# Three PSUM banks in one ring for attention scores, turned maxima and turned outputs, two for all other products, with moved places in the written-out order, on one Trainium2 core

**Trace summary.** The page is one execution under the profiler, slowest core; times in us unless marked ns, Lnnn a source line. Parts: engine busy times, 40 slices in busy tenths (PEclk is TensorE's granted clock), DMA queues, the critical chain, the costliest instruction groups (busy, mean ns, idle before and its releaser), DMA issues. The chain is left out here.

```text
span 1462.8 us, 18236 instructions
## 1 busy us (share of the span) xinstructions
PE 1280.2 (88%) x5674; PEld 572.1 (39%) x5674; DVE 894.3 (61%) x2046; ACT 665.4 (45%) x1245; POOL 526.5 (36%) x735
## 2 busy tenths in 40 slices
PE   4798989989998999998988988987889789489996
PEld 2232422433343234543533533542333255255553
DVE  4798778788886775475475475477676333023332
ACT  2255455565545555465455465454555531012222
POOL 5433241163223212243243253244232203716655
PEclk8699999999999999999999999998999899789998
DMA  7742422425312133222221222325331009514330
GB/s 242 225 131 80 130 66 73 121 61 174 122 45 66 59 88 101 66 80 59 76 70 59 78 68 58 87 62 113 88 102 23 16 15 306 184 40 58 52 46 9
DMA packets 113200, 131.66 MB, mean 90 GB/s; under 512 B 16966, under 2 KB 93254, under 8 KB 112851
## 3 DMA queue, kind: packets, MB, share of 16 engines
q1 hardware_dynamic: 102835, 119.91, 27.9%
q0 software_dynamic: 10272, 10.58, 4.3%
HBM read 83.38 MB, written 48.53 MB: 90 GB/s over the span
## 5 line engine op out<-in xcount | busy, mean ns | idle before, releaser
L1251 DVE TENSOR_REDUCE Mx<-bank 128x1 f32<-128x512 f32 x512 | 340.9, 686 | 251.6 <-PE bank L993 249.9
L889 ACT ACTIVATE prob<-bank 128x512 f32<-128x512 f32 x576 | 333.9, 596 | 297.4 <-PE bank L1019 293.6
L993 PE MATMUL bank<-KS,QS 96*128 96x512 bf16 x768 | 300.7, 393 | 39.6 <-DVE Mx L1251 16.1
L1019 PE MATMUL bank<-QS,KS 99*128 99x512 bf16 x768 | 297.0, 388 | 39.5 <-DMA QS<-MR 12.8
L1032 PE MATMUL bank<-prob,V 128*17 128x512 f32 x1536 | 209.0, 617 | 0.7 <-ACT prob L889 0.7
L889 ACT ACTIVATE prob<-prob 128x512 f32<-128x512 f32 x192 | 120.9, 630 | 154.2 <-DVE prob L1262 153.4
L1019 PEld LDWEIGHTS bank<-QS,KS 99*128 99x128 bf16 x768 | 74.9, 98 | 236.0 <-ACT prob L889 110.7
L993 PEld LDWEIGHTS bank<-KS,QS 96*128 96x128 bf16 x768 | 75.8, 99 | 185.6 <-DVE Mx L1248 53.6
L734 POOL TENSOR_SCALAR MR<-neg 16x128 bf16<-16x128 f32 x48 | 13.8, 288 | 266.7 <-ACT neg L864 266.5
L1545 POOL DMA_INDIRECT out<-yt,home x48 | 75.2, 1567 | 82.8 <-ACT yt L1569 40.7
L1248 DVE CUSTOM_DVE_ANT_0 bank<-bank,ff_h 128x512 f32<-128x512 f32 x128 | 88.0, 696 | 25.8 <-PE bank L993 25.4
(11 more groups left out here) (176 smaller groups left out, 1839.1 us busy)
## 6 DMA issues: line engine op xcount, KB each, us to landing
stack_scr<-parts SPq DMA_DIRECT2D x48, 384.0 KB, 2.6
QS<-stack_scr SPq DMA_DIRECT2D x48, 384.0 KB, 4.4
KS<-stack_scr SPq DMA_DIRECT2D x48, 384.0 KB, 5.1
stack_scr<-parts SPq DMA_DIRECT2D x48, 256.0 KB, 3.0
w_gu<-in_gate_up SPq DMA_DIRECT2D x16, 512.0 KB
stack_scr<-parts SPq DMA_DIRECT2D x48, 128.0 KB, 3.0
cT<-in_ctxT SPq DMA_DIRECT2D x8, 512.0 KB
w_dn<-in_down SPq DMA_DIRECT2D x16, 256.0 KB
```

The costliest lines, as they stand in the source:

```text
L889: act.activation(prob[:, u % NP_, j, :], src, ACT.Exp, scale=CAST).then_inc(exp_done, 1)
L993: pe.matmul(bankS[i % NS][:, :], QS[0:STACK, h, qt * P:(qt + 1) * P], KS[0:STACK, h, :], start=True, stop=True).then_inc(s_full, 1)
L1019: pe.matmul(bankT[e % NT][:, :], KS[0:ROWS, h, kt * P:(kt + 1) * P], QS[0:ROWS, h, :], start=not on_pe, stop=True).then_inc(t_full, 1)
L1251: dve.tensor_reduce(dst, b, AX.X, ALU.max).then_inc(s_read, 1)
```

**Starting point.**

| | us |
|---|---|
| three runs shown, median | 1468.95 |
| three runs shown, lowest to highest | 1464.65 to 1472.97 |
| the profiled execution, its own time | 1464.59 |
| its span from first to last instruction | 1462.8 |
| TensorE busy | 1280.2 (88% of the span) |
| VectorE busy | 894.3 (61%) |
| ScalarE busy | 665.4 (45%) |
| GpSimd busy | 526.5 (36%) |

**Computes.**

```
x = x + L0_xattn(layernorm(x), ctx, ...)      # masked self-attention, cross attention, ReLU feed-forward 256-1024-256, layer norms between
x = x + L0_ffn(layernorm(x))                  # row-wise int8 quantisation, product with int8 weights
x = x + L1_xattn(layernorm(x), ctx, ctx)      # cross attention
x = x + L1_ffn(layernorm(x))                  # top-2 of 16 experts plus a shared expert (512 wide)

scores = q @ k.T / sqrt(16) (+ mask * -1e9)
attn   = softmax(scores)                      # needs the maximum of each row
out    = attn @ v
```

**Change tried.** The score banks become three (NS = 3) and the other products' banks two (NM = 2). The turned maxima and the turned outputs leave bankM and take a turn in the score ring: `IN_BANK_S` lists all scores, `max` and `oT` in program order, `SLOT` is an operation's place in that list, and its bank is that place modulo three. `score_bank` makes TensorE wait for the reader of whatever stood three places before: VectorE's maximum, ScalarE's negation (`neg_ready`) or VectorE's division (`merged`). In the list `merge` now follows `oT` at once (before: two tiles later) and `minus` follows `max` at once (before: two tiles into the next step). Many places move by quarters of a step up to a step. In the first steps the one-rows of KS are sent early, the mask of sequence 1, its projections and its mask arithmetic come later, the residual of sequence 0 moves from step 2 to step 14, and the later weights from step 11 to step 18. In the last stream's end the third gate and up products stand ahead of the logits.

```diff
-NS, NT, NM = 2, 2, 3
+NS, NT, NM = 3, 2, 2
...
-                put(late, s, *halves("turn", p, 0), *halves("hT", p, 0), *halves("res", p, 0))
+                put(late, s, *halves("turn", p, 0), *halves("hT", p, 0))
+                place(14, *halves("res", p, 0), apart=3)
...
-                place(s + 3.5, *halves("res", p, 0), apart=2)
+                place(s + (8 if p < 2 else 3.5), *halves("res", p, 0), apart=2)
...
-                    column(s + 4.25 + 1.5 * i, n, what, m)
-                place(s - 4 if p < 2 else max(s - 4, BEGIN[p - 2, NG - 1] + 5), ("mask", p, 0))
-                place(s + 1.5, *quarters("fill", p, 0), apart=3)
+                    column(s + (6.25 + 1.25 * i if p < 2 else 4.25 + 1.5 * i), n, what, m)
+                place(s + -1.4 if p < 2 else max(s - 4, BEGIN[p - 2, NG - 1] + 5), ("mask", p, 0))
+                place(s + (6 if p < 2 else 1.5), *quarters("fill", p, 0), apart=3)
...
-            place(e + 4.25, ("logits", p))
-            place(e + 4.5, ("top", p))
-            place(e + 5, ("rank", p))
-            place(e + 5.25, ("route", p))
+            r = e + (5 if n < NB - 1 else 4.5)
+            place(r, ("logits", p))
+            place(r + 0.25, ("top", p))
+            place(r + 0.75, ("rank", p))
+            place(r + 1, ("route", p))
...
-                    place(e + 6.5 + t, ("dispatch", p, t))
+                    place(r + 2 + t, ("dispatch", p, t))
...
-                for m, step in enumerate((1, 2.25, 4.5, 5.5)):
+                for m, step in enumerate((1.5, 2.5, 3.75, 5.5)):
                     place(e + step, ("gate", 0, m), ("up", 0, m))
...
-    put(late, START[0] + 3, ("weights", 0))
+    put(early, 2, ("ones", 0))
+    put(late, START[0] + 10, ("weights", 0))
...
                 order += [("tiles", u, j)]
-                if j == 1 and max_group(u - 1) is not None:
-                    order += [("minus", max_group(u - 1))]
                 if j == 1 and out_group(u) is not None:
-                    order += [("oT", out_group(u))]
-                if j == 3 and out_group(u) is not None:
-                    order += [("merge", out_group(u))]
+                    order += [("oT", out_group(u)), ("merge", out_group(u))]
...
         if max_group(u) is not None:
-            order += [("max", max_group(u))]
+            order += [("max", max_group(u)), ("minus", max_group(u))]
...
+IN_BANK_S = [(kind, (at[0] + LEAD) * HG + at[1]) if kind == "tiles" else (kind, at[0]) for kind, *at in ORDER
+             if kind in ("max", "oT") or kind == "tiles" and at[0] + LEAD < ALL]
+SLOT = {name: i for i, name in enumerate(IN_BANK_S)}
...
+                def score_bank(*name):
+
+                    slot = SLOT[name]
+                    if slot >= NS:
+                        kind, i = IN_BANK_S[slot - NS]
+                        if kind == "tiles":
+                            pe.wait_ge(s_read, i + 1)
+                        elif kind == "max":
+                            pe.wait_ge(neg_ready, i + 1)
+                        else:
+                            pe.wait_ge(merged, i + 1)
+                    return bankS[slot % NS][:, :]
...
-                    if i >= NS:
-                        pe.wait_ge(s_read, i - NS + 1)
+                    m = score_bank("tiles", i)
...
-                    m = bank_free(("max", i))
+                    m = score_bank("max", i)
...
-                    m = bank_free(("oT", i))
+                    m = score_bank("oT", i)
```

More of the change, by code:

```diff
@@ L123, in turned @@
     def turned(step, p, i):
-        place(step, *halves("turn", p, i), apart=1)
-        place(step + 0.25, *halves("hT", p, i), apart=1)
+        apart = 2 if i == 5 or (p, i) == (B - 1, 1) else 1
+        place(step, *halves("turn", p, i), apart=apart)
+        place(step + 0.25, *halves("hT", p, i), apart=apart)
     def attended(e, n, i):
         p = n % B
-        place(e - 0.5, *halves("attT", n), apart=1)
-        place(e - 0.25, *halves("aT", n), apart=1)
+        apart = 2 if n < 2 else 1
+        place(e - 0.5, *halves("attT", n), apart=apart)
+        place(e - 0.25, *halves("aT", n), apart=apart)
         if n < MIXED:
@@ L186, in batch_order @@
             place(e + 3.75, *halves("affine", p, a), apart=1)
-            turned(e + 5.25, p, a)
+            turned(e + (5.75 if a == 2 or p == B - 1 else 5.25), p, a)
             place(e + 5.75, *halves("res", p, a), apart=1)
@@ L190, in batch_order @@
             column(first - 8.75, n, "k", 0)
-            column(first - TIGHT.get(n, 6.75), n, "q", 0)
+            column(first - TIGHT.get(n, 6.75 if a == 1 else 6.5), n, "q", 0)
             column(begin[2] - 9.75, n, "k", 1, 1.5)
@@ L211, in batch_order @@
                     place(f + step, ("norm", p, t))
-                place(f + 14.25, *halves("stats", p, 4), apart=1)
-                place(f + 15.25, *quarters("apply", p, 4), apart=1)
+                place(f + 14.5, *halves("stats", p, 4), apart=2)
+                place(f + 15.5, *quarters("apply", p, 4), apart=1)
                 place(f + 16.5, ("amax", p))
@@ L303, in jobs_made @@
         return [(kind, *at[0:2])] if not any(at[2:]) else []
-    if kind in ("max", "oT"):
-        return [(kind, *at)]
     return []
@@ L337, in jobs_read @@
         return "dve", [("up", *at)]
-    if kind == "minus":
-        return "act", [("max", *at)]
-    if kind == "merge":
-        return "dve", [("oT", *at)]
     return "dve", []
 ORDER = batch_order()
+IN_BANK_S = [(kind, (at[0] + LEAD) * HG + at[1]) if kind == "tiles" else (kind, at[0]) for kind, *at in ORDER
+             if kind in ("max", "oT") or kind == "tiles" and at[0] + LEAD < ALL]
+SLOT = {name: i for i, name in enumerate(IN_BANK_S)}
 JOB = {name: j for j, name in enumerate(job for op in ORDER for job in jobs_done(*op))}
@@ L488, in build @@
         s_read = sem("s_read")
+        max_full = sem("max_full")
+        out_full = sem("out_full")
+        merged = sem("merged")
+        neg_ready = sem("neg_ready")
         t_full = sem("t_full")
@@ L728, in minus @@
                 def minus(i):
-                    read_done(pool, ("max", i))
+                    pool.wait_ge(neg_ready, i + 1)
                     if i >= 2:
@@ L1242, in maximum @@
                     if v % HG == 0 and qt == 0 and k >= 2:
-                        dve.wait_ge(m_full, JOB[("max", k - 2)] + 1)
+                        dve.wait_ge(max_full, k - 1)
                     dst = Mx[:, k % 2, v % HG, qt:qt + 1]
-                    b = bankS[i % NS][:, :]
+                    b = bankS[SLOT["tiles", i] % NS][:, :]
                     if n < B:
@@ L1279, in merge @@
                                             ALU.mult)
-                    left(ins, ("oT", i))
+                    ins.then_inc(merged, 1)
                 def add(kind, at, src, dst, half):
```

37 lines of the change are left out of this document (19 added, 18 removed).

**Outcome.** The kernel now needs 2.5% less time.

The changed kernel takes 1431.5 us (median of 9 runs, 1428.6 to 1438.4) against 1470.0 us for the kernel before, run on the same chip. The ratio is 0.9745, with a 95% interval of 0.9724 to 0.9765: 2.5% faster. The profiled execution took 1434.9 us, with a span of 1433.1 us; against the profiled execution of before, 1464.6 us, that is 29.7 us less. That is less than the 37 us of the ratio, because the profiled execution of before is among the shortest of its kernel and the one after among the longest of its own.

What follows compares the result with a forecast made beforehand. TensorE was taken to bound the ring, transfers the start. Gains 9 + 9 + 12 + 6 less losses 4 + 6 + 3 made 23 us, from the profiled 1464.6 to 1442 us; range 1424 to 1461.

Steps and rivals of the forecast that it cites:

- the ring: From 66 to 1208 us, bounded by TensorE: its idle time of 112 us can be won; ends 3 to 32 us net.
- The start: Up to the first second score: chain 11.9 us shorter, 3.1 us of cover lost, 9 us gained; ends 6 to 12.
- third rival: Start gives its gain back: later weights land during the ring and hold TensorE up 10 us, 1452 us; chance 0.08.
- Turned maxima: In the ring, their ten waits for the division: 9 of 10.2 us gained because `merge` comes two tiles sooner.
- Third score bank: Scores' waits for maxima in the ring: 12 of 16.1 us gained in plain streams, nothing of 9.6 in masked ones.
- MR rows in the ring: Second scores' waits for MR rows: 6 of 10.1 us gained as GpSimd cuts the maxima sooner; ends 10.1 and nothing.
- Two banks for the rest: Other products in two banks instead of three: 4 us lost, 0.25 at 17 more places; ends 2 gained, 12 lost.
- What comes back at the second scores: TensorE comes sooner to the second scores' two banks and loses 6 of the ring's 27 us gained; ends 0 and 27.
- The last stream's end: Third gate and up products no longer cover VectorE's chain from logits to routing sums: 3 us lost.
- waits change their name: First rival: the ring's gain comes back as waits at the second scores, whose banks stay two; 1459 us, chance 0.21.
- the ring of three holds TensorE up: Second rival: TensorE waits for `merge` and negation, 1.02 us in each of 48 groups; 1491 us, chance 0.12.
- fourth rival: The clock: small idles from two banks at twelve stream ends cost clock, 31 us; 1473 us, chance 0.04.

Runs made afterwards that it cites:

- refined kernel: Changed kernel with early statistics, covered routing sums, some normalisations one place later, some turned attention rows one place earlier, later weights three steps later: 1412 us, ratio 0.9598.
- division late: Changed kernel with only the division of the outputs again two tiles behind their turning: ratio 1.0067 to the kernel before, 47 us more than the change.
- negation late: Changed kernel with only negation and cutting of the maxima again two tiles late: ratio 1.0113 to the kernel before, 54 us more than the change.
- statistics early: Changed kernel with the statistics of the quantised product's input two places earlier: ratio 0.9750 to the kernel before, 1 us more than the change.

**Why the prediction was right, and where it was not.**

The forecast was 1442 us, a gain of 23 us from the profiled execution; the two profiled executions differ by 29.7, and the ratio of all runs makes 37. Direction and range held. The main mechanism was right, but several terms were mis-sized, and errors of opposite sign met in the sum: that it came so near is in part luck. The ends of the ring (3 to 32) were also set narrower than the terms' own ends add up to, and no working was given for that.

- **The start** (forecast 9). The chain became 11.2 us shorter where 11.9 were forecast. The stack's landing gave 6.0 (forecast 4.3), the pairs of maxima 1.7 (1.4), GpSimd's cutting 3.1 (3.0), but the landing of the MR rows 0.4 instead of 3.2: with the later weights out of the way they still take 5.7 us. Run with the old start, the kernel loses 6 us: the three products lost their cover as forecast, and the wait at 99.97 us came, a small piece of the third rival. The refined kernel, with the weights later, doesn't have it.
- **Turned maxima** (forecast 9). The whole 10.2 us went. The turned attention rows, which wait for the same division, lost another 5.1 (5.9 to 0.8), a gain I had not counted.
- **Third score bank** (forecast 12). Mis-sized: the waits fell by 20.2 us, and with the bank given back to the other products the time is 22.5 us longer. The error was to expect nothing in masked streams, where the wait fell from 9.6 to 2.9. There was a second one: the prediction took TensorE's idle time for all that can be won in the ring. A score that starts while the product before it still runs adds 0.22 us to the busy time, one that stood adds 0.39. At the full clock 576 of 729 scores were of the first kind before and 695 of 725 are now, and the scores' share of the busy time fell from 187 to 170 us (counted in the two traces). That it is the bank shows in the run with three banks for second scores: there the second scores' share falls, from 204 us in the change to 181, and the scores' rises to 197.
- **MR rows in the ring** (forecast 6). With the first one 12.8 us became 8.8, so 4. The three waits of 1.6 us went as forecast. A new one of 1.9 us came at 99.97, so that 5.9 us are left behind the first, more than the 5 that the prediction named. The large one went from 5.4 to 4.0 only, although two indirect DMAs instead of four now stand ahead of GpSimd's cutting. The rows are cut at 976.3 us and used at 985.25, 8.9 us later, and in the kernel before it was 8.9 us as well (1006.8 to 1015.7): the loss lies behind the cutting, and there the change moved nothing.
- **Two banks for the rest** (forecast 4 lost). All other waits of products in these banks, without the sums and without those for the division, went from 24.5 to 28.1 us: 3.6 lost, near the forecast.
- **What comes back at the second scores** (forecast 6 lost). The step that failed most: with the mask products these waits went from 24.3 to 38.2 us, 13.9, close to the 15 at which the prediction would have called its main step wrong. The reason I gave, that TensorE comes sooner, is a part of it. Of the growth, 10.7 us stand behind a normalisation for which ScalarE waits for GpSimd (2.5 us before, 13.2 after). The diff showed the statistics and the normalisation moved closer, and the list showed the cutting of the maxima moved ahead on GpSimd; I priced neither. What these waits are worth in time is less: the runs that took most or half of them away won 3 us, within the interval of no change, and nothing.
- **The last stream's end** (forecast 3). The gap is 3.26 us. But the sums moved in the other three sequences as well, 1.5 to 1.9 us each; all four cost 6.4 us more than before, and the run that covers them gets 5.6 back.

Of the rivals, the first (waits change their name) is true of about half of what the bank won: with two banks the second scores wait 12 us less for ScalarE, and the kernel is 22.5 us slower. The second (the ring of three holds TensorE up) did not occur, and the experiments show why: `merge` and `minus` right behind their products take it away. It was priced at one such wait for each group, 49 us; with the division late it costs 47 us, with the negation late another 54, so the two readers together cost twice that. The reason that I gave against it, that the tile needs an exponential behind the negation anyway, fell: with the negation late alone it costs 54 us.

For the fourth rival the rows of the ring show a clock of 0.97 instead of 0.98. In the profiled pair TensorE was busy for 56 us of the ring at the lower level, 39 before; half of the 17 us more, about 9 us (an estimate), is what that cost this execution, not the 31 of the prediction. Over all executions the change does not have that loss: the median clock of whole executions is 0.962 in its 11 and 0.960 to 0.963 in the three sets of 17 of the kernel before, while the profiled execution of before had 0.965. The Trainium skill, page "TensorE: Matmul & The Clock Gate", section "A second HAM failure mode: psum-queue depth-cycling", has it that small idles between groups of matmuls make the clock swing. By that rule the changed kernel, with 137 waits where there were 185, should not have lost any, and over all executions it did not. But the number of waits alone does not give the clock: the ring with 185 waits had 0.98, one with 161 waits (the negation late) has 0.95.

With the ring 18.3 us shorter and the start 11.2, the two traces' difference is accounted for. Of the ring's part 13.4 us are idle time and 4.9 busy time. The busy time fell though three products joined it and the clock cost some 9 us; the 17 us of the scores outweigh these. What stays open: which of the new places win the 17 us with two score banks; and why the MR rows near 985 us take 7 to 13 us from the cutting to the use in different versions. Three transfers of 512 KB for the shared expert are issued right behind them, and indirect DMAs of GpSimd are issued at the same time; moving either was not tried.

**What to carry to other kernels.**

When several products take turns in one ring of banks, count for each who takes its bank next, and put each reader within that distance: here two tiles for one reader cost 50 us, and the whole gain of a third bank was 22. A wait booked on an engine is often that engine's own wait for a third one; look at what it did just before. After an edit that removes a wait, look in the new trace where it went: one edit took 5.7 us of waits away and no time, because a score and turned rows stood instead a few us from there. And idle time is not all there is to win: an engine's busy time falls too when its products follow one another without standing, and when its clock rises.

**What the runs showed of the hardware.**

The same sort of short waits cost much clock in one version and little in the other. With the division late TensorE waits 133 us in its ring, and the clock is 0.97 with 1030 us busy; with the negation late it waits 124 us, and the clock is 0.95 with 1049 us busy for the same work. The two rings, in the columns of the earlier trace rows, division late first:

```profile
54.00:1219.20 1165.20, 1029.98 (x4827) 426.14 (x4828) 787.69 (x1763) 613.36 (x1118) 372.28 (x578) 0.97 0.28 80
```

```profile
54.00:1231.90 1177.90, 1049.32 (x4827) 433.10 (x4825) 788.76 (x1763) 607.78 (x1118) 369.73 (x577) 0.95 0.28 79
```

So the 24 us by which TensorE is busier with the negation late than in the change show up nowhere as a wait. Nearly all of them are the clock, by an estimate: TensorE is busy for 100 us of this ring at the lower level, 56 in the change, and half of the 44 us more is 22. One place where the clock is lost could be seen, the late MR rows above; whether the eight MR waits of the run with the negation late (up to 9.0 us) are the whole cause was not shown. A wait need not cost clock. Behind the wait for MR rows near 100 us the next group of 77 products takes 22.8 us at a clock of 0.85 in the change (a wait of 1.9 us), and 19.6 us at 1.00 with the statistics early (2.1 us).
